# Values, inverse denominators and variances kept in PSUM banks, one layer's normalisation moved to ScalarE, and new stage orders in a four-layer graph kernel

## The chip, the cores and the metric

The kernel runs on one core of one Trainium2 chip. The metric is the device time of one execution in microseconds (us). Engines: PE is TensorE's matmul, PEld its weight load, DVE is VectorE, ACT is ScalarE, POOL is GpSimd, SP is SyncE. SBUF is the core's working memory; PSUM is the memory with eight banks that TensorE writes its results to, and that DVE and ACT can read and write. An indirect DMA is a transfer whose row numbers stand in SBUF; here POOL issues them, 128 rows of 128 floats each.

## The reference

There are 50,000 nodes with 128 features and 25,000 edges, sorted by destination. Four layers follow one another. The first is three rounds of attention over edges, each

```
x = LN(h); s = LN(x); q, k, v = split(s @ Wqkv)
att = q[src] * k[dst] * scale                # element by element
e = exp(att - segment_max(att)[dst]);  z = segment_sum(e)
r = segment_sum(v[src] * e / z[dst])         # by destination
h = h + gelu(LN(r) @ W1 + b1) @ W2 + b2
```

The second is a graph attention layer with four heads (a softmax over the edges of a destination, then a sum of weighed values), the third adds the mean of the neighbours and a matrix product, the fourth adds the mean of the neighbours and runs two more products with ReLU between. A layer norm and a ReLU stand ahead of layers two to four, and each adds its input back.

## The kernel before

All edges go through in 50 chunks of 512, four tiles of 128. After a stage that makes the first tables (`start`, to about 622 us of the span) come the three rounds (`attention_rounds`, 622 to about 3206), the graph attention layer (`layer_1`, to 4102), the third layer (`layer_2`, to 4675) and the fourth (`layer_3`, to the end). Layers two and three also carry all nodes through their products, in units of 1024, between the edges' work.

For each chunk POOL gathers the rows of the sources and, in the rounds and in `layer_1`, of the destinations from a table in HBM: 8 indirect DMAs (L596, L1008), in `layer_2` and `layer_3` 4 (L1360, L1661). At the end of a chunk it scatters 4 tiles of new rows (L606, L1018, L1370, L1671). Each round reads the table that the round before wrote, so POOL waits for all scatters of a round before it gathers for the next.

Between gather and scatter a chunk goes through some twenty stages on DVE, ACT and PE. The rows are normalised on their partitions, turned by PE into columns (features on partitions, edges along the free axis), projected, and run through scans along the edges: `max_before` (L683, L1057) is a running maximum within a destination, `sum_e` (L705, L1076) the running sum z of the exponentials, `sum_ve` (L710, L1084) the running sum u of value times exponential. `weigh_v` (L700; in `layer_1` the first instruction of `sum_e`, L1074) multiplies the projected values, which PE left in the bank `ps_v`, by the exponentials and puts the product in the SBUF tile `ve`; `inverse_z` on ACT makes 1/z as exp(-ln z) in the SBUF tile `rz`; `softmax_out` (L715, L1091) multiplies u by `rz`. In the rounds the result is centred and its variance taken by PE in the bank `ps_r`; `rstd_3` on ACT makes the inverse deviation in the SBUF tile `rc`, and `norm_3` (L719) multiplies by it. `variance_s` puts another variance in `ps_v` ahead of the values, and `project_k` fills `ps_k`. In `layer_3`, DVE normalises both sides' rows (`norm`, L145, eight instructions), ACT takes the turned columns out of PSUM with a ReLU into `sT` and `dT`, and DVE's scan `run_sum` (L1711) reads `sT`.

The order of the work is written out by hand. `run_slots` gets a list of (lag, stage) for each engine; in slot s an engine runs its stages in the order of the list, each for chunk s - lag:

```
    def slot(s):
        for lag, body, count in stages:
            if lag is None:
                body()
            elif 0 <= s - lag < count:
                body(s - lag, (s - lag) % unroll)
```

An entry `(None, v.drain)` empties DVE's pipeline between dependent instructions. Engines wait for one another through semaphores that count chunks; every engine's queue is in order, so a stage that waits holds all behind it. Buffers: three for gathered source rows, six for destination rows, one or two for nearly everything else; all eight PSUM banks are taken in the rounds and in `layer_1`.

## Time and profile before

| | |
|---|---|
| time, median of 3 runs | 5214.96 us (5209.09 to 5223.57) |
| profiled execution: time, span | 5227.1 us, 5225.1 us |
| busy: DVE | 4528.5 us, 87% |
| busy: PE | 3960.0 us, 76% |
| busy: POOL | 3923.5 us, 75% |
| busy: ACT | 3677.4 us, 70% |
| mean granted TensorE clock | 0.868 |
| instructions | 62636 |

The profile is one execution. "Busy" is the sum of an engine's instructions; a wait for a semaphore is not busy, nor is the time between two DMA issues on POOL, which the profile calls "issue". L with a number is a line of the kernel before.

### The profile page before, as it was taken

How to read it: one execution, taken by the hardware profiler on the slowest of the kernel's cores; microseconds unless marked ns; L12 is line 12 of the kernel's file. 1: busy time of each engine (PE TensorE's matmuls, PEld its weight loads, DVE VectorE, ACT ScalarE, POOL GpSimd, SP SyncE). 2: the span in 40 equal slices, each digit the busy share in tenths (PEclk: the TensorE clock that was granted, in tenths of full speed). 3: DMA queues.
4: the chain of work that ended last, by engine and by line, in shares of the span. 5: the costliest groups of instructions: out<-in, count | busy, mean ns of one | idle time of the engine just before them, and what ended most of it. 6: DMA issues, size and time to landing. Idle time of an engine off the chain costs nothing. (4 is left out here: it accounts for less than half of the span.)

```text
span 5225.1 us, 62636 instructions
## 1 busy us (share of the span) xinstructions
PE 3960.0 (76%) x13484; PEld 2088.0 (40%) x13484; DVE 4528.5 (87%) x15001; ACT 3677.4 (70%) x7316; POOL 3923.5 (75%) x3508
## 2 busy tenths in 40 slices
PE   1111289999969999987999997777676599978787
PEld 1111134444424444433444443444444355545554
DVE  6999899999869999977999996988888799977765
ACT  2333289999969999986999997766666588863222
POOL 5989767777757777756777775777777677767777
PEclk6555599999989999998999998877777799989888
DMA  6999711111111111111222223444444566652222
GB/s 231 345 342 343 257 42 48 50 49 48 47 35 47 49 49 49 49 37 50 66 68 66 66 65 86 161 170 162 162 169 148 172 216 216 216 162 76 73 73 61
DMA packets 257834, 629.87 MB, mean 121 GB/s; under 512 B 73138, under 2 KB 76340, under 8 KB 257460
## 3 DMA queue, kind: packets, MB, share of 16 engines
q1 hardware_dynamic: 148660, 402.84, 21.9%
q0 software_dynamic: 108800, 223.04, 14.7%
q8 instruction: 114, 1.87, 0.1%
q14 instruction: 260, 2.13, 0.1%
HBM read 289.00 MB, written 336.59 MB: 120 GB/s over the span
## 5 line engine op out<-in xcount | busy, mean ns | idle before, releaser
L596 POOL DMA_INDIRECT rounds_hd<-h_table,all_dst_idx x600 | 656.1, 1093 | 182.8 <-issue 181.0
L596 POOL DMA_INDIRECT rounds_hs<-h_table,all_src_idx x600 | 610.4, 1017 | 194.2 <-issue 181.9
L909 PE MATMUL rounds_ps_hid<-rounds_n,all_w 128*128 128x512 f32 x1200 | 615.2, 616 | 17.8 <-ACT rounds_hid L821 14.0
L606 POOL DMA_INDIRECT h_table<-rounds_new,all_end_idx x400 | 419.8, 1050 | 214.3 <-issue 118.3
L919 PE MATMUL rounds_ps_y<-rounds_hid,all_w 128*128 128x512 f32 x1200 | 568.0, 596 | 0.7 <-ACT rounds_hid L821 0.7
L521 PE MATMUL start_ps_cnt<-all_ones_row,start_count 1*128 1x1 f32 x400 | 93.2, 350 | 481.8 <-DVE start_count L479 481.8
L409 POOL DMA_INDIRECT start_gx<-in_x,all_dst_idx x200 | 360.8, 1804 | 100.6 <-issue 52.7
L821 ACT ACTIVATE rounds_hid<-rounds_ps_hid,all_b 128x512 f32<-128x512 f32 x600 | 395.0, 686 | 29.1 <-PE rounds_ps_hid L909 29.0
L919 PEld LDWEIGHTS rounds_ps_y<-rounds_hid,all_w 128*128 128x128 f32 x1200 | 220.3, 190 | 301.9 <-issue 264.5
L1370 POOL DMA_INDIRECT x_table<-layer_new,all_end_idx x200 | 227.7, 1138 | 84.3 <-issue 46.3
L909 PEld LDWEIGHTS rounds_ps_hid<-rounds_n,all_w 128*128 128x128 f32 x1200 | 206.7, 193 | 206.6 <-ACT rounds_hid L821 90.4
L1008 POOL DMA_INDIRECT gat_gs<-x_table,all_src_idx x200 | 236.4, 1182 | 69.5 <-issue 58.2
L1008 POOL DMA_INDIRECT gat_gd<-x_table,all_dst_idx x200 | 240.7, 1204 | 61.0 <-issue 61.0
L606 POOL DMA_INDIRECT x_table<-rounds_new,all_end_idx x200 | 206.5, 1033 | 105.6 <-issue 59.1
L521 PEld LDWEIGHTS start_ps_cnt<-all_ones_row,start_count 1*128 1x128 f32 x400 | 88.9, 323 | 486.2 <-DVE start_count L479 486.2
L1018 POOL DMA_INDIRECT x_table<-gat_new,all_end_idx x200 | 211.9, 1060 | 71.3 <-issue 59.5
L1671 POOL DMA_INDIRECT out<-layer_new,all_end_idx x200 | 217.2, 1086 | 61.0 <-issue 58.2
L1661 POOL DMA_INDIRECT layer_gs<-x_table,all_src_idx x200 | 197.9, 990 | 70.9 <-issue 50.0
L1360 POOL DMA_INDIRECT layer_gs<-x_table,all_src_idx x200 | 191.7, 959 | 68.1 <-issue 60.0
L100 DVE BATCH_NORM_STATS2 rounds_st<-rounds_hs 128x6 f32<-128x128 f32 x600 | 130.4, 280 | 128.4 <-DMA rounds_hd<-h_table,all_dst_idx 128.3
L508 ACT ACTIVATE start_h<-start_x,start_sh,start_rs 128x128 f32<-128x128 f32 x392 | 156.1, 480 | 114.0 <-DVE start_sh L128 114.0
L683 DVE TENSOR_TENSOR_SCAN rounds_mg<-rounds_att,rounds_mg,all_run_gap 128x512 f32<-128x512 f32 x150 | 192.6, 1284 | 15.2 <-issue 1.8
(294 smaller groups left out, 12936.9 us busy)
## 6 DMA issues: line engine op xcount, KB each, us to landing
layer_xe<-edges SPq DMA_DIRECT2D x100, 256.0 KB, 4.2
start_x<-in_x SPq DMA_DIRECT2D x49, 512.0 KB, 5.4
h_table<-start_h SPq DMA_DIRECT2D x49, 512.0 KB, 6.3
h_table<-start_a SPq DMA_DIRECT2D x49, 512.0 KB, 4.9
h_table<-start_b SPq DMA_DIRECT2D x49, 512.0 KB, 5.9
x_table<-start_q SPq DMA_DIRECT2D x49, 512.0 KB, 3.6
x_table<-start_p SPq DMA_DIRECT2D x49, 512.0 KB, 4.5
gat_x<-x_table SPq DMA_DIRECT2D x49, 512.0 KB, 4.9
```

Of the source, the lines that this page charges most:

```text
L409: pool.indirect_dma_start(out=tile(gx[m % 3], j), out_offset=None, in_=inp["x"][:, :], in_offset=AX(ap=tile(w["dst_idx"], c * TILES + j, 1 ...
L596: pool.indirect_dma_start(out=tile(rows, j), out_offset=None, in_=tabs[rnd][:, :], in_offset=AX(ap=tile(idx, c * TILES + j, 1), axis=0)).t ...
L606: pool.indirect_dma_start(out=tabs[rnd + 1][:, :], out_offset=AX(ap=tile(w["end_idx"], c * TILES + j, 1), axis=0), in_=tile(new[k], j), in ...
L683: v.tensor_tensor_scan(mg[k][:, :], att[k][:, 0:CHUNK], w["run_gap"][:, bass.ds(c * CHUNK, CHUNK)], mg[1 - k][:, CHUNK - 1:CHUNK], ALU.max ...
L821: a.activation(tile(hid[m % 2], j, CHUNK), ps_hid[j % 2][:, :], ACT.Gelu, bias=w["b1"][:, j:j + 1]).then_inc(t["gelu_done"], 1)
L909: pe.matmul(ps_hid[j % 2][:, :], tile(w["w1"], j), n3[m % 2][:, :], start=True, stop=True)\
L919: last = pe.matmul(t["ps_y"][:, :], tile(w["w2"], j), tile(hid[m % 2], j, CHUNK), start=j == 0, stop=j == HC - 1)
L1008: pool.indirect_dma_start(out=tile(rows, j), out_offset=None, in_=x1_tab[:, :], in_offset=AX(ap=tile(idx, c * TILES + j, 1), axis=0)).then ...
L1018: pool.indirect_dma_start(out=x2_tab[:, :], out_offset=AX(ap=tile(w["end_idx"], c * TILES + j, 1), axis=0), in_=tile(new[k], j), in_offset ...
L1370: pool.indirect_dma_start(out=x3_tab[:, :], out_offset=AX(ap=tile(w["end_idx"], c * TILES + j, 1), axis=0), in_=tile(new[k], j), in_offset ...
L1661: pool.indirect_dma_start(out=tile(gs[m % 3], j), out_offset=None, in_=x3_tab[:, :], in_offset=AX(ap=tile(w["src_idx"], c * TILES + j, 1), ...
L1671: pool.indirect_dma_start(out=out[:, :], out_offset=AX(ap=tile(w["end_idx"], c * TILES + j, 1), axis=0), in_=tile(new[k], j), in_offset=No ...
```

## The change

In the rounds: `weigh_v` writes its product back into the bank `ps_v`, `sum_ve` reads it there, `inverse_z` then writes 1/z into the same bank, and `softmax_out` reads it there; `rstd_3` writes the inverse deviation into `ps_r` and `norm_3` reads it there. The tile `ve` goes. `variance_s` moves from `ps_v` to `ps_k`, ahead of `project_k`, which now waits for `rstd_s`. `inverse_z` waits for `sum_ve` between its two instructions; `project_v` waits for `softmax_out` of the chunk before, `centred` for `norm_3` of the chunk before.

In `layer_1`: the same for the weighed values and 1/z.

In `layer_3`: the normalisation of the rows with its ReLU moves from DVE to ACT (eight instructions there, and one short one on DVE, `shifts`); the columns of the sources stay in PSUM, where `run_sum` reads them; the tile `sT` goes.

In all three, the order of the stages on every engine is another, and so are the lags; the scatter's lag is 5 instead of 6 in the rounds (and it stands behind the gather in the slot), 6 instead of 7 in `layer_1`, 6 instead of 5 in `layer_3`.

```diff
--- before.py
+++ after.py
...
+def relu_scale_and_shift(a, outs, rows, rstd, shift):
+    for j, (o, r) in enumerate(zip(outs, rows)):
+        last = a.activation(o, r, ACT.Relu, bias=shift[:, j:j + 1], scale=rstd[:, j:j + 1])
     return last
...
-                (6, scatter), (0, gather)], turns)
+                (0, gather), (5, scatter)], turns)
...
-                    v.wait_ge(t["v_bank"], 2 * g + 2)
-                    v.scalar_tensor_tensor(t["ve"][:, :], t["ps_v"][:, :], w["bqkv"][:, 2:3],
-                                           d[m % 2][:, CHUNK:2 * CHUNK], ALU.add, ALU.mult).then_inc(t["v_used"], 1)
+                    v.wait_ge(t["v_done"], g + 1)
+                    v.scalar_tensor_tensor(t["ps_v"][:, :], t["ps_v"][:, :], w["bqkv"][:, 2:3],
+                                           d[m % 2][:, CHUNK:2 * CHUNK], ALU.add, ALU.mult)
...
                 def sum_ve(c, m):
                     k = m % 2
-                    v.tensor_tensor_scan(u[k][:, :], d[k][:, 0:CHUNK], t["ve"][:, :],
-                                         u[1 - k][:, CHUNK - 1:CHUNK], ALU.mult, ALU.add)
+                    v.tensor_tensor_scan(u[k][:, :], d[k][:, 0:CHUNK], t["ps_v"][:, :],
+                                         u[1 - k][:, CHUNK - 1:CHUNK], ALU.mult, ALU.add).then_inc(t["zu_ready"], 1)
...
                     v.wait_ge(t["rz_ready"], base + c + 1)
-                    v.tensor_tensor(r[:, :], u[m % 2][:, :], rz[:, :], ALU.mult).then_inc(t["r_ready"], 1)
+                    v.tensor_tensor(r[:, :], t["ps_v"][:, :], u[m % 2][:, :], ALU.mult).then_inc(t["r_ready"], 1)
...
                     v.wait_ge(t["rstd3"], base + c + 1)
-                    v.tensor_tensor(n3[m % 2][:, :], r[:, :], rc[:, :], ALU.mult).then_inc(t["n3_ready"], 1)
+                    v.tensor_tensor(n3[m % 2][:, :], t["ps_r"][:, :], r[:, :], ALU.mult).then_inc(t["n3_ready"], 1)
...
-                (1, spread_2), (None, v.drain), (1, moments_2), (2, arguments), (0, spread_1), (2, weigh_v),
-                (None, v.drain), (3, norm_3), (2, sum_e), (2, sum_ve), (0, moments_1), (None, v.drain),
-                (1, normed_s), (2, softmax_out), (0, scale_s), (0, weigh), (1, products), (None, v.drain),
-                (1, max_before), (4, new_rows), (0, add_bias), (None, v.drain), (1, above_max)]
+                (1, scale_s), (1, weigh), (3, softmax_out), (2, products), (None, v.drain), (2, max_before),
+                (1, add_bias), (None, v.drain), (5, new_rows), (1, spread_2), (2, above_max), (None, v.drain),
+                (2, arguments), (1, moments_2), (0, spread_1), (2, weigh_v), (None, v.drain), (2, sum_e),
+                (0, moments_1), (3, norm_3), (2, sum_ve), (None, v.drain), (1, normed_s)]
...
-                    stages.insert(4, (4, add_x))
+                    stages.append((4, add_x))
...
-                    a.wait_ge(t["z_ready"], g + 1)
-                    if later(c, 1):
-                        a.wait_ge(t["r_ready"], g)
+                    a.wait_ge(t["zu_ready"], 2 * g + 1)
                     a.activation(rz[:, :], z[m % 2][:, :], ACT.Ln)
                     a.drain()
-                    a.activation(rz[:, :], rz[:, :], ACT.Exp, scale=-1.0).then_inc(t["rz_ready"], 1)
+                    a.wait_ge(t["zu_ready"], 2 * g + 2)
+                    a.activation(t["ps_v"][:, :], rz[:, :], ACT.Exp, scale=-1.0).then_inc(t["rz_ready"], 1)
...
-                    a.activation(rc[:, :], t["ps_r"][:, :], ACT.Ln, bias=eps).then_inc(t["var_used"], 1)
+                    a.activation(rc[:, :], t["ps_r"][:, :], ACT.Ln, bias=eps)
                     a.drain()
-                    a.activation(rc[:, :], rc[:, :], ACT.Exp, scale=-0.5).then_inc(t["rstd3"], 1)
+                    a.activation(t["ps_r"][:, :], rc[:, :], ACT.Exp, scale=-0.5).then_inc(t["rstd3"], 1)
...
-                (1, d_to_sbuf), (1, rstd_of_s), (2, inverse_z), (0, rstd_1), (3, gelu_table), (1, scaled_k),
-                (3, gelu(0)), (3, gelu(1)), (2, squares), (3, gelu(2)), (0, s_to_sbuf), (3, gelu(3)),
-                (3, exp_table), (2, rstd_3), (0, rstd_2), (1, exps), (0, scale_2), (0, squares_s), (3, y_to_sbuf)], turns)
+                (1, rstd_2), (1, scale_2), (3, rstd_3), (1, rstd_of_s), (1, d_to_sbuf), (4, y_to_sbuf),
+                (0, rstd_1), (2, inverse_z), (1, scaled_k), (3, gelu_table), (3, gelu(0)), (3, gelu(1)),
+                (0, s_to_sbuf), (2, squares), (3, gelu(2)), (3, gelu(3)), (3, exp_table), (0, squares_s),
+                (1, exps)], turns)
...
-                        pe.wait_ge(t["v_used"], g)
-                    pe.matmul(t["ps_v"][:, :], w["mean_op"][:, :], t["sq_s"][:, :], start=True, stop=True)\
-                      .then_inc(t["v_bank"], 1)
+                        pe.wait_ge(t["k_ready"], g)
+                    pe.matmul(t["ps_k"][:, :], w["mean_op"][:, :], t["sq_s"][:, :], start=True, stop=True)\
+                      .then_inc(t["k_bank"], 1)
...
+                    pe.wait_ge(t["rstd_s"], g + 1)
+                    pe.matmul(t["ps_k"][:, :], tile(w["wqkv"], 1), dT[m % 2][:, :], start=True, stop=True)\
+                      .then_inc(t["k_bank"], 1)
+
+                def project_v(c, m):
                     if later(c, 1):
-                        pe.wait_ge(t["k_ready"], g)
-                    pe.matmul(t["ps_k"][:, :], tile(w["wqkv"], 1), dT[m % 2][:, :], start=True, stop=True)\
-                      .then_inc(t["k_done"], 1)
-
-                def project_v(c, m):
+                        pe.wait_ge(t["r_ready"], base + c)
                     pe.matmul(t["ps_v"][:, :], tile(w["wqkv"], 2), sT[m % 2][:, :], start=True, stop=True)\
-                      .then_inc(t["v_bank"], 1)
+                      .then_inc(t["v_done"], 1)
 
                 def centred(c, m):
                     g = base + c
                     pe.wait_ge(t["r_ready"], g + 1)
                     if later(c, 1):
-                        pe.wait_ge(t["var_used"], g)
+                        pe.wait_ge(t["n3_ready"], g)
                     pe.matmul(t["ps_r"][:, :], w["center"][:, :], r[:, :], start=True, stop=True).then_inc(t["r_bank"], 1)
 
...
-                (1, d_to_cols), (1, variance_s), (3, up(0)), (4, y_to_rows), (3, up(1)), (1, project_k),
-                (1, project_q), (2, centred), (0, s_to_cols), (3, up(2)), (3, up(3)), (2, variance),
-                (3, down(0)), (3, down(1)), (1, project_v), (0, weigh_s), (3, down(2)), (3, down(3))], turns)
+                (4, y_to_rows), (0, s_to_cols), (2, centred), (3, up(2)), (3, up(3)), (0, weigh_s),
+                (2, variance), (1, project_v), (3, down(0)), (3, down(1)), (3, down(2)), (0, variance_s),
+                (0, d_to_cols), (3, down(3)), (2, up(0)), (0, project_k), (2, up(1)), (0, project_q)], turns)
...
-                (0, load_nodes, UNITS), (6, store_nodes, UNITS), (7, store_edges)],
+                (0, load_nodes, UNITS), (5, store_nodes, UNITS), (6, store_edges)],
...
-                (7, scatter), (0, gather)], turns)
+                (0, gather), (6, scatter)], turns)
...
-                (None, v.drain), (6, arguments), (3, moments), (5, max_before), (7, softmax_out),
-                (2, node_shifts, UNITS), (5, node_rows(1), UNITS), (6, sum_e), (7, new_rows),
-                (1, node_spread, UNITS), (None, v.drain), (5, above_max), (3, shifts), (6, sum_ve),
-                (1, node_moments, UNITS), (4, node_rows(0), UNITS), (7, biased_rows), (0, add_bias, UNITS),
-                (4, leaky), (2, spread)],
+                (1, node_spread, UNITS), (4, max_before), (5, node_rows(0), UNITS), (5, node_rows(1), UNITS),
+                (2, node_shifts, UNITS), (7, biased_rows), (5, sum_e), (2, spread), (6, new_rows),
+                (None, v.drain), (5, sum_ve), (1, node_moments, UNITS), (2, moments), (0, add_bias, UNITS),
+                (4, above_max), (3, leaky), (None, v.drain), (2, shifts), (4, arguments), (5, softmax_out)],
...
-                (3, logits), (2, norm), (0, node_rstd, UNITS), (2, node_to_sbuf(1), UNITS), (5, inverse_z),
-                (4, exps), (2, s_to_sbuf), (1, node_to_sbuf(0), UNITS), (1, rstd), (2, d_to_sbuf),
-                (0, node_norm, UNITS)], turns)
+                (2, node_norm, UNITS), (2, logits), (4, inverse_z), (1, rstd), (0, node_rstd, UNITS), (1, norm),
+                (3, exps), (1, s_to_sbuf), (2, node_to_sbuf(0), UNITS), (2, node_to_sbuf(1), UNITS),
+                (1, d_to_sbuf)], turns)
...
-                    pe.wait_ge(t["v_used"], c)
+                    pe.wait_ge(t["r_ready"], c)
...
-                (3, project_v), (1, node_layer_2(0), UNITS), (1, s_to_cols), (0, node_to_cols(0), UNITS),
-                (0, node_to_cols(1), UNITS), (1, d_to_cols), (4, r_to_rows), (1, project),
-                (1, node_layer_2(1), UNITS)], turns)
+                (1, project), (2, node_layer_2(0), UNITS), (2, node_layer_2(1), UNITS), (2, project_v),
+                (1, node_to_cols(0), UNITS), (0, s_to_cols), (1, node_to_cols(1), UNITS), (0, d_to_cols),
+                (3, r_to_rows)], turns)
...
-                (0, gather), (5, scatter)], turns)
+                (0, gather), (6, scatter)], turns)
...
-            def norm(c, m):
+            def shifts(c, m):
                 k = m % 2
                 v.wait_ge(t["rstd"], c + 1)
-                if later(c, 1):
-                    v.wait_ge(t["d_turned"], c)
-                normalise(v, [tile(x, j) for x in (xs, xd) for j in tiles],
-                          [tile(g, j) for g in (gs[m % 3], xe[m]) for j in tiles], mom[k], rs[k])\
-                    .then_inc(t["x_ready"], 1)
+                shift_of(v, sh[k], mom[k], rs[k], 2 * TILES).then_inc(t["stats"], 1)
 
             def same_run(c, m):
...
-                v.wait_ge(t["cols_ready"], 2 * c + 1)
-                v.tensor_tensor_scan(total[k][:, :], t["same"][:, :], t["sT"][:, :],
+                v.wait_ge(t["turned"], 2 * c + 1)
+                v.tensor_tensor_scan(total[k][:, :], t["same"][:, :], t["ps_s"][:, :],
...
-                (0, spread), (None, v.drain), (0, moments), (1, run_sum), (None, v.drain), (3, new_rows),
-                (0, same_run), (0, norm), (1, averages)], turns)
+                (0, spread), (None, v.drain), (1, same_run), (0, moments), (None, v.drain), (0, shifts),
+                (2, averages), (4, new_rows), (1, run_sum)], turns)
...
-            def s_to_sbuf(c, m):
-                a.wait_ge(t["s_turned"], c + 1)
-                if later(c, 1):
-                    a.wait_ge(t["sum_ready"], c)
-                a.activation(t["sT"][:, :], t["ps_s"][:, :], ACT.Relu).then_inc(t["cols_ready"], 1)
+            def norm(c, m):
+                k = m % 2
+                a.wait_ge(t["stats"], 2 * c + 2)
+                if later(c, 1):
+                    a.wait_ge(t["turned"], 2 * c)
+                relu_scale_and_shift(a, [tile(x, j) for x in (xs, xd) for j in tiles],
+                                     [tile(g, j) for g in (gs[m % 3], xe[m]) for j in tiles], rs[k], sh[k])\
+                    .then_inc(t["x_ready"], 1)
 
...
-                (2, first_relu), (0, rstd), (2, second_relu), (1, d_to_sbuf), (0, s_to_sbuf)], turns)
+                (0, rstd), (0, norm), (1, d_to_sbuf), (3, second_relu), (2, first_relu)], turns)
...
-                    pe.wait_ge(t["cols_ready"], 2 * c - 1)
+                    pe.wait_ge(t["sum_ready"], c)
...
-                (2, fc1), (1, average), (2, fc2), (0, s_to_cols), (1, self_and_neigh), (0, d_to_cols)], turns)
+                (1, average), (0, s_to_cols), (0, d_to_cols), (3, fc2), (2, fc1), (1, self_and_neigh)], turns)
```

## Rows read from the trace of the kernel before

**Rows 1.** Windows by stage: window, length, busy us (x count) of each engine, clock, DMA.
```profile
1570.00:2270.00 700.00, 651.70 (x1802) 288.56 (x1801) 647.17 (x1973) 649.02 (x1160) 544.28 (x512) 1.00 0.16 49
...
2430.00:3130.00 700.00, 661.19 (x1829) 290.58 (x1828) 677.89 (x2042) 660.49 (x1175) 536.49 (x518) 1.00 0.22 66
...
3300.00:4040.00 740.00, 523.42 (x1957) 316.14 (x1956) 642.35 (x2144) 498.73 (x1181) 586.30 (x505) 0.77 0.48 165
...
4710.16:4751.11 40.95, 38.33 (x210) 25.86 (x209) 39.85 (x165) 15.40 (x32) 31.20 (x32) 1.00 0.29 91
...
4800.00:5160.00 360.00, 290.49 (x1256) 189.69 (x1255) 250.84 (x1025) 94.79 (x198) 279.20 (x266) 0.84 0.24 73
```

**Rows 2.** Waits: engine, line, what it waited for: us in total, times, longest us.
```profile
POOL rounds_hs L596 <- issue: 181.9, 597, 0.3
...
DVE rounds_st L100 <- DMA rounds_hd<-h_table,all_dst_idx: 128.3, 89, 18.3
```

**Rows 3.** Timeline, second round: start us, duration us, engine, instruction.
```profile
2024.89 0.73 DVE L678 SCALAR_TENSOR_TENSOR rounds_att<-rounds_ps_q,all_bqkv,rounds_ks 128x512 f32<-128x512 f32 x1
...
2025.02 0.95 POOL L596 DMA_INDIRECT rounds_hd<-h_table,all_dst_idx  x1 [0.30 <-issue]
...
2035.89 1.26 DVE L710 TENSOR_TENSOR_SCAN rounds_u<-rounds_d,rounds_u,rounds_ve 128x512 f32<-128x512 f32 x1
...
2035.97 1.98 POOL L596 DMA_INDIRECT rounds_hs<-h_table,all_src_idx  x1 [0.30 <-issue]
```

**Rows 4.** Timeline, graph attention layer.
```profile
3603.97 1.28 DVE L1084 TENSOR_TENSOR_SCAN gat_u<-gat_d,gat_u,gat_ve 128x512 f32<-128x512 f32 x1
...
3604.76 1.24 POOL L1008 DMA_INDIRECT gat_gd<-x_table,all_dst_idx  x1 [0.30 <-issue]
```

**Rows 5.** Timeline, fourth layer.
```profile
4905.75 1.25 DVE L1711 TENSOR_TENSOR_SCAN layer_sum<-layer_same,layer_sum,layer_sT 128x512 f32<-128x512 f32 x1
...
4906.12 1.66 POOL L1671 DMA_INDIRECT out<-layer_new,all_end_idx  x1 [0.30 <-issue]
```

**Rows 6.** One line's instructions in steady stretches: count, ns, first and last start.
```profile
L700 DVE SCALAR_TENSOR_TENSOR rounds_ve<-rounds_ps_v,all_bqkv,rounds_d x43: 729/732/739, 1573.4 to 2260.5; 128x512 f32<-128x512 f32 x43
...
L700 DVE SCALAR_TENSOR_TENSOR rounds_ve<-rounds_ps_v,all_bqkv,rounds_d x43: 731/732/741, 2441.5 to 3116.7; 128x512 f32<-128x512 f32 x43
...
L1057 DVE TENSOR_TENSOR_SCAN gat_mg<-gat_att,gat_mg,all_run_gap x43: 1244/1251/1278, 3303.3 to 4038.1; 128x512 f32<-128x512 f32 x43
...
L1711 DVE TENSOR_TENSOR_SCAN layer_sum<-layer_same,layer_sum,layer_sT x40: 1248/1252/1283, 4755.0 to 5178.5; 128x512 f32<-128x512 f32 x40
```

**Rows 7.** Groups by line: count, busy us, mean ns, idle before.
```profile
L710 DVE TENSOR_TENSOR_SCAN rounds_u<-rounds_d,rounds_u,rounds_ve 128x512 f32<-128x512 f32 x150 | 191.8, 1279 | 0.0
...
L719 DVE TENSOR_TENSOR rounds_n<-rounds_r,rounds_rc 128x512 f32<-128x512 f32 x150 | 103.8, 692 | 32.3 <-ACT rounds_rc L810 16.9 <-issue 2.2
...
L727 DVE TENSOR_TENSOR rounds_new<-rounds_ps_y,rounds_hd 128x512 f32<-128x512 f32 x100 | 66.7, 667 | 18.5 <-PE rounds_ps_y L928 18.2 <-issue 0.3
...
L791 ACT ACTIVATE rounds_d<-rounds_d 128x1024 f32<-128x1024 f32 x150 | 158.4, 1056 | 12.4 <-DVE rounds_d L693 2.1
...
L808 ACT ACTIVATE rounds_rc<-rounds_ps_r,all_eps_col 128x512 f32<-128x512 f32 x150 | 103.1, 687 | 3.8 <-PE rounds_ps_r L899 2.0
...
L133 ACT ACTIVATE gat_xs<-gat_gs,gat_sh,gat_rs 128x128 f32<-128x128 f32 x200 | 82.3, 482 | 34.8 <-DVE gat_sh L128 34.6
```

**Rows 8.** Timeline of DVE and ACT, third round.
```profile
2744.12 0.28 ACT L120 ACTIVATE rounds_lv<-rounds_mb,all_eps_col 128x4 f32<-128x4 f32 x1
...
2744.47 0.20 ACT L122 ACTIVATE rounds_rb<-rounds_lv 128x4 f32<-128x4 f32 x1
...
2745.22 0.86 DVE L100 BATCH_NORM_STATS2 rounds_st<-rounds_hs 128x6 f32<-128x128 f32 x4
...
2745.71 1.26 ACT L756 ACTIVATE rounds_xd<-rounds_xd,rounds_rb 128x128 f32<-128x128 f32 x4
...
2750.61 0.61 DVE L105 BATCH_NORM_AGGREGATE rounds_ma<-rounds_st 128x2 f32<-128x6 f32 x8
```

56 lines of the change are left out of this document (28 added, 28 removed).

## The prediction

> **What bounds the kernel now.** I read first the windows by stage [rows 1], then the waits [rows 2], then timelines [rows 3, 4, 5], the periods of single lines [rows 6], and last the groups by line [rows 7].
>
> POOL's share of busy time looks harmless, but in the windows 544.28 us of 700 in the second round are spent in 512 instructions, and the waits say that POOL stands 181.9 us in 597 pieces, none above 0.3 us, in "issue": about 0.305 us between one indirect DMA and the next [rows 1, 2]. 544.28 + 512 x 0.305 is 700.4: POOL has no pause. The same sum gives 740.3 of 740 us in the graph attention layer and 360.3 of 360 in the fourth, but 694.5 of 700 in the third round. So POOL's queue of DMA issues sets the pace in rounds one and two, in `layer_1` and in `layer_3`; DVE waits for its gathers (128.3 us in 89 pieces in the rounds) [rows 2].
>
> How long is one issue? In a stretch of the fourth layer without disturbance 32 take 31.20 us, 0.975 each [rows 1]. With the gap that is 1.28, thus 15.36 us for a slot of twelve (rounds, `layer_1`) and 10.24 for one of eight (`layer_3`). The slots really last 16.36 in the second round, 16.08 in the third, 17.50 in `layer_1` and 10.86 in `layer_3`: the first and last start of one line, divided by count less one [rows 6]. The rest is in longer issues: means of 1.063, 1.036, 1.161 and 1.050 us [rows 1].
>
> What lengthens them is in the timelines. `sum_ve`, a scan with SBUF inputs alone, starts at 2035.89 and lasts 1.26; the DMA that POOL starts at 2035.97 takes 1.98, and ends 0.80 us behind the scan's end [rows 3]. A DMA that starts inside L678, an instruction of DVE with one input in PSUM, takes 0.95 [rows 3]. `sum_ve` of `layer_1` with 0.49 us left stretches the DMA to 1.24 [rows 4], `run_sum` in `layer_3` to 1.66 [rows 5]. So a DVE instruction with both streams in SBUF, already running when the issue starts, holds it to its own end plus about 0.78; one that reads PSUM does not.
>
> The third round also has `add_x`. There DVE is busy 677.89 of 700 us, 15.58 of its 16.08 us slot; the half microsecond left is drains and gaps. DVE bounds it. With the same half microsecond, the second round's 647.17 busy (15.13 a slot) makes a DVE floor of 15.6, and `layer_1`'s 642.35 (15.19) one of about 15.7 [rows 1, 6].
>
> **The change part by part.** *`layer_3`.* `run_sum` now reads PSUM. In the trace 41 of the 50 have a DMA start inside them, like the pair of rows 5; the average hold is about 0.66 us, and a slot lies 10.86 - 10.24 = 0.62 above POOL's floor [rows 1, 6]. Nothing else in a slot of that layer holds POOL often. 41 x 0.62 = **-25 us**. Cover: ACT takes eight normalisations at about 0.48 us (the same instruction in `layer_1`) [rows 7], 3.9 us more on 2.9 us a slot, less one copy; DVE loses eight. Both stay far below 10.24 [rows 1]. The bounds: +5 for a scatter one slot later at the end, -30 if the remaining excess goes too.
>
> *`layer_1`.* `sum_ve` (46 pairs like rows 4, on average 0.32 us, 14.7) and `softmax_out` (five, 2.1) stop holding POOL: -17. Of the excess over 0.975 in the window, 0.186 x 505 = 94 us [rows 1], the other scans and products (`max_before`, `sum_e`, above all) remain, and they meet POOL at other offsets in the new order. Bounds: -17 if the rest stays the same, (17.50 - 15.7) x 50 = -90 if all is gone. Since four of six holders stay as they are, I stand near the first: **-25**.
>
> *Rounds one and two.* `sum_ve` is met ten or eleven times a round, 1.0 us each [rows 3], 23 us together with the other round's; `norm_3` and `softmax_out`, both SBUF now, are met about 30 times, 13 us. Not all of it comes off a slot, because DVE's 15.6 waits close behind POOL's 16.36. And the order moves `sum_e`, still a scan of two SBUF streams, to the place right behind `weigh_v`, ahead of `norm_3` and not behind it; there a DMA of the second half of the slot often starts. Bounds: -0.76 x 100 = -76 with DVE at its floor, and +60 if `sum_e` is met in nearly every slot (0.9 x 100, less the 27 to 36 that go). In between, **-10**.
>
> *Third round.* DVE bounds it, so only the lengths count. A tensor_tensor with one PSUM input takes 667 ns against 692 from SBUF [rows 7]: `softmax_out` and `norm_3` give 0.05 us. A scan from PSUM, an instruction that writes PSUM from DVE (`weigh_v`), and ACT's writes into PSUM are not in these rows; by the 732 ns of L700 against 692 [rows 6, 7] I take +0.05 for the scan and for `weigh_v` together. Sum **0**, bounds 8 us either way.
>
> *Waits.* `project_k` behind `rstd_s`, `project_v` behind `softmax_out`, `centred` behind `norm_3`: each holds PE's queue, which is busy 651.70 of 700 us [rows 1] and so has only 1.1 us a slot to spare; in the new lists each releaser runs most of a slot earlier, so I cost them at nothing; if that cover is gone, the price is the stall of the fourth rival. `inverse_z`'s second half, now behind `sum_ve`, holds ACT, about 0.8 us a slot free (649.02 busy), for up to one scan; in ACT's list it stands eight entries behind the work that releases `sum_ve`. Gathers and scatters change places on POOL's queue, but their cyclic order is the same one. The lags of the scatter (one slot less in rounds and `layer_1`, one more in `layer_3`) move fill and drain by at most some 5 us a stage; the way of a chunk is about as long, so nothing.
>
> The sum is -25 - 25 - 10 + 0 = -60. The profiled execution took 5227.1 us, 12 above the median 5214.96; I take the difference from either: 5167 for an execution like it, **5155** for the median.
>
> The Trainium skill, page "SBUF — State Buffer", section "Who interferes with whom", states that VectorE and GpSimd share a port pair and that whichever starts first makes the other wait, as a VectorE instruction with two SBUF inputs and a GpSimd one that reads SBUF do, but reports that tensor_tensor did not stall the generation of DMA descriptors (why, it only infers). This trace disagrees with the second part: 1.98 us against 0.975 under a scan of SBUF streams [rows 1, 3]. By the page's rule the holds are something else's and the change would relieve nothing; the time would be that of the third rival.
>
> **The rivals.** *More is relieved.* If the new order puts POOL's issues beside PSUM instructions, slots go to DVE's floors: -76 in rounds one and two, -90 and -25 in the other layers, 5024; half of it is 5120 and 5070 lies between. For it: most holds are accidents of phase, and one line alone was met 41 times of 50 in `layer_3`. Against: the scans that stay are 1.28 us long each.
>
> *The rounds give back what the layers gain.* +0.4 us in each of 100 slots from `sum_e` meeting an issue makes +40 against -50: 5205, no change.
>
> *The holds do not depend on where the operand lies.* Then only durations and order are left: 5215. L678 in rows 3 speaks against it.
>
> *Slower: ACT is late for `norm_3`.* In the new lists `arguments` releases `exps` on ACT, and behind that come `rstd_2`, `scale_2` and `rstd_3`, without a break: 1.06 + 0.48 + 1.26 + 1.32 = 4.1, some 4.3 us with gaps (`rstd_3`'s two instructions counted as its first one twice) [rows 7, 8]. Meanwhile DVE has `moments_2`, `spread_1` 0.86, `weigh_v` 0.73 (which itself waits for `exps`), a drain, `sum_e` 1.28 and `moments_1` 0.61 [rows 6, 7, 8], about 4.1 with that wait. DVE then stands 0.2 us at `norm_3`, with `sum_ve`, and through it `inverse_z` and the next slot, queued behind it. In rounds one and two that fits into the distance from 15.6 to 16.36; from 0.8 us on it decides there, and in the third round every bit counts. A stall of 1 us more is +1.0 x 150 = +150 - 50: 5315; 0.5 us give about 5240.
>
> **How the numbers follow.** Three tenths of a per cent, 16 us, is about what a measurement of this kernel tells from no change. Chances: the forecast's case 0.54 (5115 to 5199), more relieved 0.20 (5024 to 5115), the rounds give it back 0.10 and holds independent of the operand 0.04 (5199 to 5231), slower by the stall 0.12 (5231 and above). Faster 0.74, same 0.14, slower 0.12 follow. The range may leave out 0.2: from 5065, which takes in half of the second case, to 5235, which leaves out most of the stall.
>
> **What would show it.** Right: `run_sum` with an input in PSUM, POOL's mean issue in the fourth layer near 0.98 and its slot near 10.25; in `layer_1` a mean issue of about 1.12 and a slot of 17; in the first two rounds slots of 16.2 with POOL still without a pause; in the third a slot of 16.1 with DVE waiting for nothing. Wrong: POOL's issues as long as before beside PSUM scans; DVE idle at `norm_3` with ACT's `rstd_3` as releaser; PE idle at `project_k` or `project_v`; `sum_ve` from PSUM much longer than 1.28 us; or slots below 15.8 in the rounds.

## The result, and the profile after

The changed kernel takes 5081.25 us (median of 4 runs, 5080.63 to 5083.21) against 5212.55 for the kernel before, measured beside it; the ratio is 0.9747, 95% interval 0.9735 to 0.9760. That is -131 us where -60 were forecast: inside the range of 5065 to 5235, in the right direction, and more than twice the forecast. The profiled execution took 5083.21 us (span 5081.4) against 5227.1.

Where it went is read from the first gather of each stage to the first gather of the next (layer_3: to the end of the span):

| us | round 1 | round 2 | round 3 | layer_1 | layer_2 | layer_3 |
|---|---|---|---|---|---|---|
| before | 864.7 | 867.5 | 854.9 | 891.1 | 575.7 | 546.3 |
| after | 829.3 | 829.6 | 853.6 | 846.4 | 575.6 | 521.7 |
| difference | -35.4 | -37.9 | -1.3 | -44.7 | -0.1 | -24.6 |
| forecast | -5 | -5 | 0 | -25 | 0 | -25 |

The table compares the two profiled executions, 144 us apart; the one of the kernel before lies 15 us above its median, and it is the only trace of that kernel. The forecast's -10 is for rounds one and two together.

The windows of steady stretches, answering to [rows 1] (window, length, busy us and count of PE, PEld, DVE, ACT, POOL, granted clock, DMA share, GB/s):

```profile
1560.00:2200.00 640.00, 610.38 (x1724) 272.92 (x1725) 618.18 (x1889) 616.88 (x1110) 489.61 (x494) 1.00 0.18 51
...
2400.00:3050.00 650.00, 615.00 (x1709) 268.58 (x1709) 630.62 (x1906) 610.65 (x1098) 501.60 (x488) 1.00 0.23 66
...
3240.00:3940.00 700.00, 516.17 (x1987) 314.42 (x1986) 651.97 (x2159) 508.91 (x1204) 544.43 (x511) 0.80 0.54 176
...
4650.00:5010.00 360.00, 271.79 (x1331) 186.31 (x1330) 201.19 (x855) 188.35 (x459) 274.09 (x283) 0.91 0.26 78
```

In the second round POOL still has no pause: 489.61 + 494 x 0.305 is 640.3 of 640. But its mean issue is 0.991 us where it was 1.063; in layer_1 it fell from 1.161 to 1.065 and in layer_3 from 1.050 to 0.969, no more than the 0.975 of the undisturbed stretch. The granted clock is the same in the rounds; in layer_1 and layer_3 it rose (0.77 to 0.80, 0.84 to 0.91), where PE is busy 71 to 81% of the time and so does not set the pace. The busy shares of PE, DVE and ACT grew in the second round because a slot is shorter: DVE still works 15.1 us of each.

One line's instructions over the same stages, answering to [rows 6] (the slot is last start less first, divided by count less one):

```profile
L706 DVE SCALAR_TENSOR_TENSOR rounds_ps_v<-rounds_ps_v,all_bqkv,rounds_d x41: 731/736/744, 1566.3 to 2190.0; 128x512 f32<-128x512 f32 x41
...
L706 DVE SCALAR_TENSOR_TENSOR rounds_ps_v<-rounds_ps_v,all_bqkv,rounds_d x40: 733/741/743, 2415.0 to 3039.1; 128x512 f32<-128x512 f32 x40
...
L1064 DVE TENSOR_TENSOR_SCAN gat_mg<-gat_att,gat_mg,all_run_gap x43: 1257/1266/1282, 3245.5 to 3925.4; 128x512 f32<-128x512 f32 x43
...
L1711 DVE TENSOR_TENSOR_SCAN layer_sum<-layer_same,layer_sum,layer_ps_s x35: 1266/1270/1272, 4654.1 to 5001.1; 128x512 f32<-128x512 f32 x35
```

Slots of 15.59 in the second round (before 16.36), 16.00 in the third (16.08), 16.19 in layer_1 (17.50) and 10.21 in layer_3 (10.86). DVE's floor for the second round had been put at 15.6.

The waits, answering to [rows 2], say who follows whom now:

```profile
POOL rounds_hs L602 <- issue: 181.9, 597, 0.3
...
DVE rounds_st L100 <- DMA rounds_hd<-h_table,all_dst_idx: 61.5, 10, 18.4
```

DVE waited 89 times for a gather in the rounds, now 10 times: POOL's gathers are no longer late for DVE. The timeline of a second-round slot, answering to [rows 3], shows why:

```profile
1900.97 0.94 POOL L602 DMA_INDIRECT rounds_hd<-h_table,all_dst_idx  x1 [0.30 <-issue]
...
1902.22 0.94 POOL L602 DMA_INDIRECT rounds_hd<-h_table,all_dst_idx  x1 [0.30 <-issue]
...
1902.31 1.28 DVE L689 TENSOR_TENSOR_SCAN rounds_mg<-rounds_att,rounds_mg,all_run_gap 128x512 f32<-128x512 f32 x1
...
1903.47 0.94 POOL L602 DMA_INDIRECT rounds_hd<-h_table,all_dst_idx  x1 [0.31 <-issue]
...
1910.28 1.28 DVE L711 TENSOR_TENSOR_SCAN rounds_z<-rounds_d,rounds_z 128x512 f32<-128x512 f32 x1
...
1911.12 1.24 POOL L602 DMA_INDIRECT rounds_hs<-h_table,all_src_idx  x1 [0.30 <-issue]
...
1912.59 1.27 DVE L716 TENSOR_TENSOR_SCAN rounds_u<-rounds_d,rounds_u,rounds_ps_v 128x512 f32<-128x512 f32 x1
...
1912.66 0.96 POOL L602 DMA_INDIRECT rounds_hs<-h_table,all_src_idx  x1 [0.30 <-issue]
```

`sum_ve` (L716) with an issue 0.07 us behind its start: 0.96 us, where the same meeting cost 1.98 before. `sum_e` (L711), of two SBUF streams, is met and holds, 1.24. And `max_before` (L689), which held an issue in 46 slots of 50 before, now starts 0.09 us behind an issue and holds none. I added up over all slots what POOL's issues last beyond 0.965 us and put it down to the DVE instruction inside which each begins (for `arguments`, in rounds one and two before, also when it begins up to 0.013 us ahead of it):

| us held in a stage | round 1 | round 2 | round 3 | layer_1 | layer_3 |
|---|---|---|---|---|---|
| before | 55 | 58 | 43 | 110 | 29 |
| of it `max_before` | 25.9 | 25.9 | 25.8 | 24.9 | - |
| of it `arguments` | 12.1 | 13.2 | 8.0 | 4.4 | - |
| after | 18 | 18 | 37 | 61 | 3 |
| of it `max_before` | 0.9 | 2.0 | 17.8 | 24.0 | - |
| of it `sum_e` | 13.2 | 12.6 | 13.9 | 6.9 | - |

The differences of this table, 37, 39, 6, 49 and 27 us, are those of the stages but for POOL's pauses at the start and the end of a stage, which grew by 1 to 5 us (by 5 in the third round). Between start and end POOL pauses nowhere in these five stages (but once, 0.14 us, in the second round after), so issues, gaps and holds always add up to the slot, whichever engine sets the pace. Who does is told by DVE's waits: before, it waited for a gather in nearly every steady slot of rounds one and two; after, in none, nor in the third round of either kernel.

`arguments` is two tensor_scalars with a single SBUF stream each, so two streams are not the only case that holds.

In layer_1 `max_before` (L1064) still holds an issue in 36 slots; here it is the last scatter of a chunk:

```profile
3602.91 1.27 DVE L1064 TENSOR_TENSOR_SCAN gat_mg<-gat_att,gat_mg,all_run_gap 128x512 f32<-128x512 f32 x1
...
3603.28 1.68 POOL L1025 DMA_INDIRECT x_table<-gat_new,all_end_idx  x1 [0.30 <-issue]
```

The changed instructions themselves, by line, answering to [rows 7] (count | busy, mean ns | idle before):

```profile
L716 DVE TENSOR_TENSOR_SCAN rounds_u<-rounds_d,rounds_u,rounds_ps_v 128x512 f32<-128x512 f32 x150 | 190.6, 1270 | 0.0
...
L725 DVE TENSOR_TENSOR rounds_n<-rounds_ps_r,rounds_r 128x512 f32<-128x512 f32 x150 | 99.0, 660 | 20.4 <-ACT rounds_ps_r L815 20.3
...
L721 DVE TENSOR_TENSOR rounds_r<-rounds_ps_v,rounds_u 128x512 f32<-128x512 f32 x150 | 102.4, 682 | 3.2 <-ACT rounds_ps_v L805 3.2
...
L706 DVE SCALAR_TENSOR_TENSOR rounds_ps_v<-rounds_ps_v,all_bqkv,rounds_d 128x512 f32<-128x512 f32 x150 | 110.8, 739 | 8.2 <-ACT rounds_d L797 8.2
...
L805 ACT ACTIVATE rounds_ps_v<-rounds_rz 128x512 f32<-128x512 f32 x150 | 90.3, 602 | 13.5 <-DVE rounds_u L716 3.3 <-issue 0.3
```

A scan from PSUM takes 1270 ns against 1279, a product from PSUM 660 to 682 against 692, `weigh_v` into PSUM 739 against 732, and ACT writes PSUM in 602. None of this is worth more than 0.05 us a slot. The 20.3 us that DVE waited at `norm_3` (L725) are six waits, all while the pipeline empties at the ends of the three rounds:

```profile
DVE rounds_n L725 <- ACT rounds_ps_r L815: 20.3, 6, 5.8
```

### The profile page after: what moved, and what is told of

It reads as the page before. It is cut to its first block and busy times, and to the rows that moved or that the text cites. A ratio compares the mean times of both kernels' runs of the same rounds, so it can differ in the third digit from the quotient of the medians.

```text
span 5081.4 us, 62411 instructions
## 1 busy us (share of the span) xinstructions
PE 3865.7 (76%) x13484; PEld 2048.6 (40%) x13484; DVE 4426.7 (87%) x14651; ACT 3786.9 (75%) x7666; POOL 3766.4 (74%) x3508
## 5 line engine op out<-in xcount | busy, mean ns | idle before, releaser
L602 POOL DMA_INDIRECT rounds_hs<-h_table,all_src_idx x600 | 621.4, 1036 | 194.2 <-issue 181.9
L602 POOL DMA_INDIRECT rounds_hd<-h_table,all_dst_idx x600 | 594.2, 990 | 182.9 <-issue 182.9
L612 POOL DMA_INDIRECT h_table<-rounds_new,all_end_idx x400 | 396.6, 992 | 217.2 <-issue 117.9
L1025 POOL DMA_INDIRECT x_table<-gat_new,all_end_idx x200 | 224.2, 1121 | 72.5 <-issue 58.5
L1015 POOL DMA_INDIRECT gat_gs<-x_table,all_src_idx x200 | 209.1, 1046 | 72.1 <-issue 58.5
L1015 POOL DMA_INDIRECT gat_gd<-x_table,all_dst_idx x200 | 207.2, 1036 | 61.0 <-issue 53.0
L1675 POOL DMA_INDIRECT out<-layer_new,all_end_idx x200 | 197.1, 986 | 62.6 <-issue 59.4
L1243 PE MATMUL gat_ps_v<-gat_sT,all_l_w 128*128 128x512 f32 x100 | 97.9, 1080 | 183.5 <-DVE gat_r L1098 183.5
L100 DVE BATCH_NORM_STATS2 layer_st<-layer_gs 128x6 f32<-128x128 f32 x400 | 86.6, 279 | 162.2 <-DMA layer_gs<-x_table,all_src_idx 162.1
```

The source lines that it names most:

```text
L602: pool.indirect_dma_start(out=tile(rows, j), out_offset=None, in_=tabs[rnd][:, :], in_offset=AX(ap=tile(idx, c * TILES + j, 1), axis=0)).t ...
L612: pool.indirect_dma_start(out=tabs[rnd + 1][:, :], out_offset=AX(ap=tile(w["end_idx"], c * TILES + j, 1), axis=0), in_=tile(new[k], j), in ...
L1015: pool.indirect_dma_start(out=tile(rows, j), out_offset=None, in_=x1_tab[:, :], in_offset=AX(ap=tile(idx, c * TILES + j, 1), axis=0)).then ...
L1025: pool.indirect_dma_start(out=x2_tab[:, :], out_offset=AX(ap=tile(w["end_idx"], c * TILES + j, 1), axis=0), in_=tile(new[k], j), in_offset ...
L1675: pool.indirect_dma_start(out=out[:, :], out_offset=AX(ap=tile(w["end_idx"], c * TILES + j, 1), axis=0), in_=tile(new[k], j), in_offset=No ...
```

## The experiments

Each kernel is read by its stages, since a stage ends before the next begins. In the stages that an experiment leaves as changed, rounds one and two came back within 2 us (in one kernel), the third and layer_3 within 1 us of the table above; but layer_1, as changed, took 846.4, 856.5, 847.4, 846.7 and 847.4 us in five kernels, so less than some 10 us is not read there. Where the expectations say 518 for layer_3, the table above has 521.7.

**Operands back in SBUF, new order kept (places1, places2).** For a round in the list, the bank is exchanged for a tile:

```diff
-v.scalar_tensor_tensor(t["ps_v"][:, :], t["ps_v"][:, :], w["bqkv"][:, 2:3],
+v.scalar_tensor_tensor(t["ve" if rnd in (0, 2) else "ps_v"][:, :], t["ps_v"][:, :], w["bqkv"][:, 2:3],
...
-v.tensor_tensor(r[:, :], t["ps_v"][:, :], u[m % 2][:, :], ALU.mult).then_inc(t["r_ready"], 1)
+v.tensor_tensor(r[:, :], t["rz" if rnd in (1, 2) else "ps_v"][:, :], u[m % 2][:, :], ALU.mult).then_inc(t["r_ready"], 1)
```

These are lines of places1; likewise `rc` for `norm_3`, `ve` and `rz` in layer_1, and `sT` (copied by ACT) in layer_3. In places2 the list for the weighed values is the first round alone, so its third round has only the inverse deviation in SBUF, though the expectation names the weighed values too.

> The changed kernel with its new order, but operands back in SBUF: the weighed values in the first round; 1/z and the inverse deviation in the second; all three in the third; the weighed values in layer_1; the sources' columns (copied by ACT) in layer_3. Theory: a DVE instruction with two SBUF streams holds a DMA issue that starts inside it, one with a PSUM stream does not, so the places matter even in the new order. In the first round an issue starts 0.07 us behind the start of sum_ve and would last 1.98 instead of 0.96: slot 16.2 instead of 15.57, +30 us. Second round 15.6 to 15.9, third 16.0 to 16.3, layer_1 within 10 us of 846, layer_3 back at a slot of about 10.9, +25 us. Whole: about 5145. Rival, the order alone did it: all stages within 5 us of the changed kernel, about 5083.

> The changed kernel with its new order, but operands back in SBUF: all three in the first round, 1/z alone in the second, weighed values and inverse deviation in the third, weighed values and 1/z in layer_1. Layer_3 as changed. Theory (place of the operand): first round slot 16.2 to 16.5, +30 to +45 us; second 15.6 to 15.8; third 16.0 to 16.3; layer_1 +5 to +20 us; whole about 5140. Rival, the order alone: 5083.

Measured 5263.69 and 5269.37 us (ratios 1.0078, interval 1.0049 to 1.0107, and 1.0089, 1.006 to 1.0118): 0.8 and 0.9% slower than the kernel before. By stage, against the changed kernel:

| in SBUF | stage | us | difference |
|---|---|---|---|
| weighed values | round 1 | 881.0 | +52 |
| 1/z | round 2 | 897.8 | +68 |
| 1/z, inverse deviation | round 2 | 898.5 | +69 |
| inverse deviation | round 3 | 851.4 | -2 |
| all three | round 1 | 946.9 | +118 |
| all three | round 3 | 900.7 | +47 |
| weighed values | layer_1 | 854.2 | +8 |
| weighed values, 1/z | layer_1 | 850.8 | +4 |
| sources' columns | layer_3 | 534.9 | +13 |

The place of the operands decides in the rounds; the rival that the order alone did it is out there. What counts is the values and 1/z: the inverse deviation cost 1 us beside 1/z and nothing alone. The sizes of the theory were too small by far in the rounds (30 to 45 us expected in the first, at most some 15 in the second) and too large in layer_3 (25 us). The timeline of places2, first round, shows what it had left out:

```profile
1109.82 1.28 DVE L716 TENSOR_TENSOR_SCAN rounds_u<-rounds_d,rounds_u,rounds_ve 128x512 f32<-128x512 f32 x1
...
1109.88 2.01 POOL L602 DMA_INDIRECT rounds_hs<-h_table,all_src_idx  x1 [0.30 <-issue]
...
1113.50 0.69 DVE L721 TENSOR_TENSOR rounds_r<-rounds_rz,rounds_u 128x512 f32<-128x512 f32 x1
...
1113.68 1.33 POOL L602 DMA_INDIRECT rounds_hs<-h_table,all_src_idx  x1 [0.31 <-issue]
...
1115.01 1.28 DVE L689 TENSOR_TENSOR_SCAN rounds_mg<-rounds_att,rounds_mg,all_run_gap 128x512 f32<-128x512 f32 x1
...
1115.32 1.73 POOL L602 DMA_INDIRECT rounds_hs<-h_table,all_src_idx  x1 [0.30 <-issue]
```

`sum_ve` now holds an issue to 2.01, as foreseen. That puts all later issues elsewhere: `softmax_out` (L721) is met, 1.33, and then `max_before` (L689), 1.73, which had held none. Each hold shifts the next issue into the next SBUF instruction. The slots (first and second round):

```profile
L711 DVE TENSOR_TENSOR_SCAN rounds_z<-rounds_d,rounds_z x41: 1283/1284/1339, 707.0 to 1435.8; 128x512 f32<-128x512 f32 x41
...
L711 DVE TENSOR_TENSOR_SCAN rounds_z<-rounds_d,rounds_z x41: 1283/1284/1285, 1653.1 to 2337.2; 128x512 f32<-128x512 f32 x41
```

are 18.22 and 17.10 us. In layer_1, by contrast, the places change nothing beyond its spread of some 10 us.

**The order before, operands in PSUM (oldorder).** The lists and lags of the rounds are those of the kernel before; in layer_3 too, and DVE normalises there, but `run_sum` reads the bank. The sources' ReLU in that layer is left out.

```diff
-                (1, scale_s), (1, weigh), (3, softmax_out), (2, products), (None, v.drain), (2, max_before),
+                (1, spread_2), (None, v.drain), (1, moments_2), (2, arguments), (0, spread_1), (2, weigh_v),
```

and in layer_3, against the kernel before:

```diff
-                v.tensor_tensor_scan(total[k][:, :], t["same"][:, :], t["sT"][:, :],
+                v.tensor_tensor_scan(total[k][:, :], t["same"][:, :], t["ps_s"][:, :],
```

> The rounds with the changed operands (PSUM banks) but the lists and lags of the kernel before; layer_3 as before but run_sum reads the sources' columns in PSUM (their ReLU is left out, DVE still normalises, old order); layer_1 as changed. Theory: in the rounds the holds by max_before and above_max, 38 of 54 us a round, come from the old order and stay, so the slots of rounds one and two are 16.0 to 16.2 and the rounds take about 2570 us against 2587 before and 2512 changed; layer_3 gets its whole gain from the operand alone, slot 10.25, about 522 us. Whole about 5140. Rival, the operands alone did it: slots of 15.6 in the first two rounds, 5085. Second rival, layer_3 needs the normalisation on ACT: its slot stays at 10.8, 546 us.

Measured 5136.84 us (ratio 0.9835, 0.9807 to 0.9864). The rounds took 850.3, 847.8 and 854.9: -14, -20 and 0 against before, where the new order on top gives another -21, -18 and -1. The second round's slots are 15.93, a little below the 16.0 to 16.2 of the theory, and DVE waits for a gather in every steady one of them. The theory's second holder was misnamed: it is not `above_max`, with 1 us a round, but `arguments`. The holds of `max_before` (L689) and of `arguments` (L698, L699) are there as before:

```profile
1901.89 1.28 DVE L689 TENSOR_TENSOR_SCAN rounds_mg<-rounds_att,rounds_mg,all_run_gap 128x512 f32<-128x512 f32 x1
...
1902.65 1.27 POOL L602 DMA_INDIRECT rounds_hd<-h_table,all_dst_idx  x1 [0.30 <-issue]
...
1906.73 1.27 POOL L612 DMA_INDIRECT h_table<-rounds_new,all_end_idx  x1 [0.30 <-issue]
...
1906.73 0.39 DVE L698 TENSOR_SCALAR rounds_d<-rounds_d 128x512 f32<-128x512 f32 x1
...
1907.04 0.42 DVE L699 TENSOR_SCALAR rounds_d<-rounds_d 128x512 f32<-128x512 f32 x1
```

Layer_3 took 525.3 us, with slots of 10.20 where the changed kernel has 10.21: 21 of its 24.6 us come from the operand alone (with the copy by ACT that falls away with it), the rest from shorter pauses at the start and the end.

**One small instruction more (extra, loop).** A statistics instruction of 0.28 us on DVE in the first round, a copy of 0.31 us on ACT in the second; in `extra` at the end of DVE's slot and late in ACT's, in `loop` behind `products` and ahead of `rstd_1`; in `extra` layer_1 and layer_3 have one more on DVE too, in `loop` layer_3 alone, a tensor_tensor.

```diff
+                def extra(c, m):
+                    v.bn_stats(t["ex%d" % (m % 2)][:, 0:6], w["ident"][:, :])
...
-                (1, scale_s), (1, weigh), (3, softmax_out), (2, products), (None, v.drain), (2, max_before),
+                (1, scale_s), (1, weigh), (3, softmax_out), (2, products)] + ([(1, extra)] if rnd == 0 else []) + [(None, v.drain), (2, max_before),
```

These are lines of `loop`.

> The changed kernel with one small instruction more in every slot: on DVE in the first round (statistics of a 128x128 tile, about 0.2 us), on ACT in the second (a copy of a 128x128 tile, about 0.3 us), nothing in the third, on DVE in layer_1 and in layer_3. Theory: DVE bounds the first two rounds now, so the first round's slot grows by the instruction, 15.57 to about 15.8 (+11 us); the second round by nothing or less than 0.1; layer_1 and layer_3 are bound by POOL and stay within 5 us. Whole about 5093. Rival, POOL bounds the rounds too: first round unchanged. Second rival, ACT bounds them: the second round grows by 0.3 a slot, +15 us.

> The changed kernel with, in the first round, the small DVE instruction (about 0.2 us) right behind products instead of at the end of the slot; in the second round the small ACT instruction (about 0.3 us) right ahead of rstd_1; in layer_3 a tensor_tensor of two SBUF streams, 128x512, right ahead of run_sum, where DVE has time to spare. Theory: the slots of rounds one and two are set by a loop, exps, ACT's list up to rstd_1, products, DVE's list up to arguments, 6.9 + 8.6 = 15.57 us. Then both additions count in full: first round 15.75 to 15.8 (+10 us over the changed kernel), second 15.8 to 15.9 (+14 us). Rival, POOL's issues set the slot: both within 4 us. In layer_3 theory: issues that start inside the addition are held, slot 10.3 to 10.6, +5 to +20 us; rival, no hold: within 2 us of the changed kernel's 518.

`extra` took 5081.09 us (ratio 0.9729, 0.97 to 0.9757): +3 us in the first round instead of +11, +1 in the second, -2 in layer_1, -1 in layer_3. So DVE, though it stands nowhere long, was not the whole bound: by `early2` below, where its slot comes down to 15.50, it had about 0.1 us a slot left. `loop` took 5100.66 (0.9777, 0.9749 to 0.9806): +7 and +7 us, about half of what the loop alone would give. In its second round DVE now waits for `rstd_1` once a slot (1560 to 2200 us; L638 is `scale_s` there; us in total, times, longest):

```profile
DVE rounds_xs L638 <- ACT rounds_ra L122: 9.2, 40, 0.3
```

That round also shows that holds follow the pace as well as set it. The only addition is a copy on ACT, yet the holds on POOL rose from 18 to 26 us, just the 7 us that the round got longer, and POOL still had no pause in its steady slots. The loop can be seen in the changed kernel's timeline:

```profile
1907.25 0.48 DVE L699 TENSOR_SCALAR rounds_d<-rounds_d 128x512 f32<-128x512 f32 x1
...
1907.76 1.06 ACT L797 ACTIVATE rounds_d<-rounds_d 128x1024 f32<-128x1024 f32 x1
...
1914.49 0.21 ACT L122 ACTIVATE rounds_ra<-rounds_lv 128x8 f32<-128x8 f32 x1
...
1914.73 0.69 DVE L637 TENSOR_TENSOR rounds_xs<-rounds_hs,rounds_ra 128x512 f32<-128x512 f32 x1
...
1922.82 0.48 DVE L699 TENSOR_SCALAR rounds_d<-rounds_d 128x512 f32<-128x512 f32 x1
```

`arguments` (L699) ends at 1907.73, `exps` follows at 1907.76 on ACT, `rstd_1` ends at 1914.70, `scale_s` (L637), which the expectations count under `products`, follows at 1914.73 on DVE, and the next `arguments` ends at 1923.30: 15.57 us, the slot. In layer_3 the tensor_tensor of two SBUF streams, 0.68 us, was met in 9 slots only (+3 us, below its expectation): in a stage paced by POOL, an instruction stands at a fixed place against the issues, and this one mostly stood between two.

**`rstd_1` earlier (early, early2), `max_before` behind `node_rows` in layer_1 (early2).**

```diff
-                (1, rstd_2), (1, scale_2), (3, rstd_3), (1, rstd_of_s), (1, d_to_sbuf), (4, y_to_sbuf),
-                (0, rstd_1), (2, inverse_z), (1, scaled_k), (3, gelu_table), (3, gelu(0)), (3, gelu(1)),
+                (1, rstd_2), (1, scale_2), (3, rstd_3), (1, rstd_of_s), (1, d_to_sbuf), (0, rstd_1),
+                (4, y_to_sbuf), (2, inverse_z), (1, scaled_k), (3, gelu_table), (3, gelu(0)), (3, gelu(1)),
...
-                (1, node_spread, UNITS), (4, max_before), (5, node_rows(0), UNITS), (5, node_rows(1), UNITS),
+                (1, node_spread, UNITS), (5, node_rows(0), UNITS), (5, node_rows(1), UNITS), (4, max_before),
```

> The changed kernel with rstd_1 two entries earlier in ACT's list (behind rstd_of_s, ahead of d_to_sbuf); in layer_3 a tensor_tensor with one PSUM stream and one SBUF stream, 128x512, right ahead of run_sum. Theory (loop over rstd_1): the loop gets up to 1.2 us shorter, and DVE's own work sets the slots of rounds one and two, 15.45: about -6 us a round against the changed kernel; the third round, already bound by DVE, stays. Rival, POOL's issues set the slot: within 2 us. Layer_3, theory (a PSUM stream never holds): within 2 us of 518; rival (any DVE instruction holds): +5 to +20 as with two SBUF streams.

> The changed kernel with rstd_1 one entry earlier (behind d_to_sbuf, ahead of y_to_sbuf); in layer_1 max_before behind node_rows in DVE's list; in layer_3 a tensor_scalar from SBUF to SBUF, 128x512 f32, right ahead of run_sum. Theory: rounds one and two 15.45 to 15.5, -4 to -6 us a round. Layer_1: the scan then starts 1.2 us later against POOL's issues, nearly one whole issue period, so it holds about as much: within 10 us of 846. Layer_3: a tensor_scalar in SBUF holds an issue too, but lasts only 0.4 us: +2 to +10 us; rival, one SBUF stream never holds: within 2 us.

One entry earlier took 6.6 and 3.6 us off rounds one and two; the second round's slot in `early2`:

```profile
L711 DVE TENSOR_TENSOR_SCAN rounds_z<-rounds_d,rounds_z x42: 1282/1284/1285, 1561.1 to 2196.4; 128x512 f32<-128x512 f32 x42
```

is 15.50 us. Two entries earlier (5088.9 us, ratio 0.9755, 0.9726 to 0.9783) gave +2 and +4 us, so the theory that DVE's own work would set 15.45 then holds for the one place and not for the other. The trace of `early` shows why: `d_to_sbuf` (L771) then stands behind `rstd_1`, PE's `project_k` (L888) waits for it, `project_q` (L881) stands behind that, and DVE, free at 1922.15, waits for it at `products` (L684), 0.12 to 0.13 us in nearly every slot:

```profile
1919.32 1.13 PE L888 MATMUL rounds_ps_k<-rounds_dT,all_wqkv 128*128 128x512 f32 x2 [0.33 <-ACT rounds_dT L771]
...
1921.14 1.02 PE L881 MATMUL rounds_ps_q<-rounds_sT,all_wqkv 128*128 128x512 f32 x2
...
1922.27 0.75 DVE L684 SCALAR_TENSOR_TENSOR rounds_att<-rounds_ps_q,all_bqkv,rounds_ks 128x512 f32<-128x512 f32 x1
```

`early2` took 5049.61 us (0.9679, 0.9619 to 0.9739), most of it by a surprise: layer_1 took 811.4 us where no difference was expected. Neither the tensor_tensor with a PSUM stream nor the tensor_scalar in SBUF moved layer_3 by more than 1 us, and the one with two SBUF streams hardly did, so the times tell little. The issues that began inside them tell more: with two SBUF streams 9 of 11 were held, to as much as 1.47 us; with one in PSUM none of 14, all at most 0.98; inside the tensor_scalar 6 began, and the only one with more than 0.2 us of it left took 1.20.

**A second scan in layer_3 (scan_sbuf, scan_psum).** Longer than the time between two issues, in a place where DVE has time, once from SBUF, once from PSUM:

```diff
+                v.tensor_tensor_scan(t["px%d" % k][:, :], t["same"][:, :], w["l3_b4"][:, :],
+                                     total[1 - k][:, CHUNK - 1:CHUNK], ALU.mult, ALU.add)
                 v.tensor_tensor_scan(total[k][:, :], t["same"][:, :], t["ps_s"][:, :],
```

with `t["ps_s"]` for `w["l3_b4"]` in the other.

> The changed kernel with a second scan in layer_3, right ahead of run_sum, of two SBUF streams (its result is not used; 1.28 us, longer than the 1.28 us from one issue of POOL to the next, so no phase misses it); DVE has the time. In the rounds rstd_1 one entry earlier, layer_1 as changed. Theory: nearly every slot of layer_3 has one issue held, 0.2 to 0.7 us: slot 10.4 to 10.9, layer_3 +10 to +35 us over 518. Rival, a scan does not hold: within 2 us. Rounds one and two 822 to 826 us as before with this place of rstd_1; layer_1 845 to 857.

> The same second scan in layer_3, but its second stream comes from the bank of the sources' columns in PSUM. In the rounds as changed; in layer_1 max_before behind node_rows. Theory: nothing is held, layer_3 within 2 us of 518 and its slot 10.20. Rival, the length of the DVE instruction counts and not the place of its operand: +10 to +35 us as with two SBUF streams. Layer_1: 811 us again if its gain comes from the place of max_before, about 846 if the earlier rstd_1 of another run's rounds or chance made it.

The same slot in both, the scan from SBUF first (timeline, then the window):

```profile
4806.49 1.27 DVE L1711 TENSOR_TENSOR_SCAN layer_px<-layer_same,layer_sum,all_l_b 128x512 f32<-128x512 f32 x1
...
4807.38 1.14 POOL L1665 DMA_INDIRECT layer_gs<-x_table,all_src_idx  x1 [0.30 <-issue]
...
4650.00:5010.00 360.00, 260.59 (x1318) 171.75 (x1317) 236.72 (x853) 184.21 (x447) 276.20 (x276) 0.94 0.25 76
```

```profile
4806.38 1.27 DVE L1711 TENSOR_TENSOR_SCAN layer_px<-layer_same,layer_sum,layer_ps_s 128x512 f32<-128x512 f32 x1
...
4807.27 0.95 POOL L1665 DMA_INDIRECT layer_gs<-x_table,all_src_idx  x1 [0.30 <-issue]
...
4650.00:5010.00 360.00, 256.37 (x1333) 170.51 (x1332) 242.26 (x887) 188.79 (x461) 273.89 (x283) 0.97 0.25 78
```

The scan starts 0.89 us ahead of the issue in both and lasts 1.27 in both. With two SBUF streams the issue takes 1.14, to 0.76 behind the scan's end; with one in PSUM 0.95. This came in some 46 of 50 slots, 13.6 us together, and layer_3 took 535.1 us against 523.6, slots of 10.46 and 10.21. That a DVE instruction of two SBUF streams holds an issue that starts inside it, and that the bank takes the hold away, is shown here with nothing else changed in that stage. The whole kernels took 5085.38 and 5066.15 us.

**A better version (best).** `early2` without the addition in layer_3.

> The changed kernel with rstd_1 one entry earlier in the rounds and max_before behind node_rows in layer_1, and nothing else. From the stages: rounds one and two -7 and -4 us, layer_1 -35 us against the changed kernel's profile: 5036 to 5063, ratio to the kernel before about 0.968. Rival: layer_1's gain was chance, 5070.

Measured 5029.9 us (median of 5; 5024.21 to 5056.71), ratio 0.9642, 0.9618 to 0.9667: faster than both kernels. The profiled execution took 5052.70, inside the expected 5036 to 5063, with 832.7 us in layer_1; the median lies below that range. With 811.4 in `early2` and 841.8 in `scan_psum` the new place of `max_before` gave layer_1 5 to 35 us, the 5 of them within its spread. The three differ by their holds, 22, 49 and 55 us: `max_before` held an issue in 12, 31 and 38 slots. `early2` stays nearly to the end in slots of some 0.2 us of holds, where the others pass after some 12 (`scan_psum`) and 20 chunks (`best`) to some 1.3. What tips executions of the same instructions over is open.

## Why the prediction was right or wrong

**What bounds the kernel** was right in the main: POOL's issues, lengthened by DVE instructions of two SBUF streams, and DVE's floors. It left out `arguments`, with one stream each and 12 to 13 us of holds in each of the first two rounds. The 694.5 of 700 us for the third round were misread: the window begins inside POOL's pause at the start of that round, and from 2436 on 536.47 + 518 x 0.305 is 694.5 of 694.

```profile
2436.00:3130.00 694.00, 655.76 (x1814) 288.08 (x1813) 672.31 (x2030) 654.74 (x1165) 536.47 (x518) 1.00 0.22 66
```

POOL has no pause there either. That DVE leads in that round was right all the same, since it waits for no gather in it. The third round moved by -1.3 us, layer_2, whose 33 us of holds lie behind a busier DVE, by -0.1.

**Layer_3**, -25 forecast, -24.6 measured; by the operand, 21 of it shown in `oldorder`.

**Layer_1**, -25 forecast, -44.7 measured, and for another reason than the one costed. With the operands back in SBUF it stays at 851 to 854, within its spread. So the 17 us of `sum_ve` and `softmax_out` are not what was won; what is left is the other lists, with all holds of 110 us now 61. Most of that fall is in `sum_e` (23 to 7 us), `biased_rows` (23 to 6) and `above_max` (17 to 2), while `add_bias` rose from 1 to 16. That the lists alone did it is argued by elimination, not shown. I had said that the other scans would meet POOL at other offsets and then priced that at 8 us. The lists of before with the new operands were not tried: with one bank for both, `project_v` would wait three slots for `softmax_out`.

**Rounds one and two** hold the failed step: the term of -10, "in between" bounds of -76 and +60. Measured -73, at the lower bound, with slots below 15.8, which the prediction had named as a sign of being wrong. Two sub-steps were wrong. First, I took away only the holds of the instructions whose operand moves (36 us in three rounds). The holds of `max_before` and `arguments`, 38 of some 55 us a round, depend on where POOL's issues fall. With the old order they stay (oldorder still has 37 and 35 us of holds, 32 and 31 of them by these two); with the new one and the operands in PSUM, 2 to 3 us are left. Second, the fear that `sum_e` would be met in nearly every slot came true, 42 of 50, but at 0.31 us each and not the 0.9 that I had priced. It cost nothing more: 12 x (0.965 + 0.305) and 0.36 of holds are 15.60, the slot that ACT and DVE's loop of 15.57 takes anyway. The case "more is relieved", given 0.20, is what happened, and 5081 lies in its 5024 to 5115. What took POOL's place as the bound of the rounds is that loop. It is akin to the one of the rival of a stall, but closed over `rstd_1` and not over `norm_3`, where DVE waits in no steady slot. (Twice L808's 687 ns in that rival is 1.37 and not 1.32 us, which decides nothing.)

**In the rounds the order and the operands need each other.** In us of rounds one and two together: before 1732, operands alone 1698, both 1659; the new order with all operands in SBUF 947 in the first round alone, 82 more than before. The prediction added the parts as if each had its own price.

**Holds that do not depend on the operand's place**, 0.04: out, by the two scans. The Trainium skill, page "SBUF — State Buffer", section "Who interferes with whom", says that tensor_tensor did not stall the generation of descriptors; `softmax_out`, a tensor_tensor from SBUF in places2, stands over an issue of 1.33 us. The trace disagrees for these DMAs, and by it the forecast's mechanism stands; the prediction had set a scan, not a tensor_tensor, against that sentence. These DMAs are indirect, with row numbers in SBUF, and no run here has a plain one, so whether the page is right on plain ones is open.

## What to carry to other kernels

Where one engine issues transfers back to back, look for DVE instructions with two SBUF streams, and for tensor_scalars from SBUF to SBUF, under the long issues; one of two streams kept in a PSUM bank takes the hold away at the same duration. Don't price such holds one by one: each shifts all later issues, so that one operand can cost nothing or 1.4 us a slot, and where another engine leads, holds only fill up its slot; price the floor of the next engine or loop, and give the chance to it. A new order is then tried with the operands in their new places: here the order alone lost 82 us in a round, and the operands alone won less than half.

## What was not expected of the hardware

One operand in SBUF, 1/z, cost 68 us in the second round by holds in three instructions (`max_before`, `sum_e` and `softmax_out`), only one of which reads it. Moving two entries of hand-written lists, `rstd_1` and `max_before`, took another 51 us (5081.25 to 5029.9), and layer_1 with the same instructions took between 811 and 842 us.
